# Score blocks in bursts of three PSUM buffers, with one dedicated bank left for dense tiles

**Profile.** How to read it: one execution, slowest core, us unless ns; L and a number is a source line. 1 busy time by engine, 2 the same in 40 slices (tenths; PEclk the granted TensorE clock), 3 DMA queues, 4 the chain that set the end, 5 groups by cost and what they waited for, 6 DMA issues and landing times.

```text
span 1237.4 us, 46537 instructions; the slowest of 8 cores (1222.3 to 1237.4 us)
## 1 busy us (share of the span) xinstructions
PE 1174.2 (95%) x19034; PEld 582.9 (47%) x19044; DVE 763.4 (62%) x1083; ACT 715.3 (58%) x979; POOL 388.7 (31%) x480
## 2 busy tenths in 40 slices
PE   5998999899999999999999999999998999989996
PEld 2455544444444444446655555544444444434453
DVE  0012367567785767852558475655778477776887
ACT  1344657567677777854334544557667677667221
POOL 5001215521164111541216511452116401265152
PEclk9999999999999999999999999999999999989999
DMA  9978558965423258043585626452451426722303
GB/s 135 149 235 233 118 154 194 186 190 172 173 90 110 87 165 234 18 153 113 159 268 185 180 94 230 168 148 91 173 202 53 147 87 197 266 79 87 136 3 136
DMA packets 42688, 185.56 MB, mean 150 GB/s; under 512 B 6392, under 2 KB 7024, under 8 KB 27376
## 3 DMA queue, kind: packets, MB, share of 16 engines
q0 software_dynamic: 19584, 117.45, 33.3%
q1 hardware_dynamic: 22896, 65.13, 16.3%
HBM read 173.91 MB, written 31.72 MB: 166 GB/s over the span
## 4 chain that ended last, share of the span: by engine, by line
PE 85%; DMA 5%; issue 5%; POOL 2%; DVE 1%; ACT 1%; SPq 0%; POOLq 0%; DVEq 0%; ACTq 0%
PE DB L914 54%; PE S L985 11%; PE PVb L1037 11%; PE S L914 6%; PE DB L1020 2%; PE DB L969 2%; DMA ring<-wscr 2%; DMA ring<-wq 1%; ACT P L1117 1%; DMA x<-x 1%; DMA rb<-rscr 0%; POOL krelu L1356 0%; DMA rscr<-rec 0%; POOL rbuf L1349 0%; DMA y<-x 0%
## 5 line engine op out<-in xcount | busy, mean ns | idle before, releaser
L1117 ACT ACTIVATE P<-S 128x1024 bf16<-128x1024 f32 (+3 forms) x640 | 538.4, 898 | 142.4 <-PE S L985 140.9
L914 PE MATMUL DB<-xT,ring 128*32 128x512 bf16 (+1 forms) x3304 | 208.8, 380 | 18.9 <-DMA ring<-wq 13.9
L985 PE MATMUL S<-QO,Kt 64*128 64x512 bf16 (+3 forms) x1280 | 178.8, 352 | 11.3 <-ACT P L1117 8.5
L1037 PE MATMUL PVb<-P,Vt 128*32 128x512 bf16 (+3 forms) x2560 | 178.0, 355 | 2.8 <-DVE P L1162 2.4
L1371 POOL TENSOR_TENSOR QO<-u_s,rb 128x512 bf16<-128x512 f32 x63 | 88.9, 1412 | 279.8 <-DMA rb<-rscr 278.6
L1307 POOL DMA_DIRECT2D ring<-wscr x88 | 51.2, 582 | 335.9 <-PE DB L914 251.9
L914 PEld LDWEIGHTS DB<-xT,ring 128*32 128x32 bf16 (+1 forms) x3304 | 109.1, 97 | 90.4 <-issue 26.0
L1189 DVE TENSOR_TENSOR psum<-psum,P 128x2048 bf16<-128x2048 bf16 x96 | 121.1, 1262 | 37.4 <-ACT P L1117 36.3
L1162 DVE TENSOR_TENSOR P<-P,tri_s 128x512 bf16<-128x512 bf16 x128 | 71.6, 560 | 94.5 <-ACT P L1117 94.3
L914 PE MATMUL DB<-xk,ring 128*32 128x512 bf16 (+1 forms) x1824 | 112.3, 382 | 5.3 <-issue 2.8
L914 PE MATMUL DB<-ring,QO 128*32 128x512 bf16 (+1 forms) x1807 | 111.4, 379 | 4.6 <-issue 2.9
(11 more groups left out here) (145 smaller groups left out, 1401.0 us busy)
## 6 DMA issues: line engine op xcount, KB each, us to landing
ring<-wscr POOLq DMA_DIRECT2D x88, 1024.0 KB, 6.6
rb<-rscr SPq DMA_DIRECT2D x126, 128.0 KB, 4.0
x<-x SPq DMA_DIRECT2D x28, 512.0 KB, 6.2
y<-x SPq DMA_DIRECT2D x28, 512.0 KB, 5.6
wscr<-ring SPq DMA_DIRECT2D x12, 1024.0 KB, 8.2
xT<-xt POOLq DMA_DIRECT2D x6, 1024.0 KB, 11.4
ring<-wq POOLq DMA_DIRECT2D x8, 256.0 KB, 22.5
ring<-wk POOLq DMA_DIRECT2D x8, 256.0 KB, 23.0
```

Of the source, the lines that this page charges most:

```text
L914: mi = nc.tensor.matmul(out=out[r:r + w], lhsT=lhs[:, r:r + w], rhs=rhs, start=(cch == 0), stop=(cch == NCH - 1))
L985: mi = nc.tensor.matmul(out=S[k % 2][:, 512 * hh:512 * hh + n], lhsT=Kt[r, T * t + 128 * j:T * t + 128 * j + 128], rhs=QO[g % 2][r, SPW * ...
L1037: mi = nc.tensor.matmul(out=PVb[r:r + 32, q0:SPW], lhsT=Vt[:, D * j + 128 * t + r:D * j + 128 * t + r + 32], rhs=P[:, o:o + n], start=j == ...
L1117: nc.scalar.activation(out=P[:, p0:p0 + 1024].rearrange("p (h w) -> p h w", w=512)[:, :, 0:n], in_=S[k % 2][:].rearrange("p (h w) -> p h w ...
```

**Timings so far.**

| | before |
|---|---|
| median of 3 runs (lowest to highest) | 1235.18 us (1233.79 to 1238.94) |
| span of the profiled execution (slowest core; all cores 1222.3 to 1237.4) | 1237.4 us |
| TensorE matmul (PE) busy | 1174.2 us, 95% |
| VectorE (DVE) busy | 763.4 us, 62% |
| ScalarE (ACT) busy | 715.3 us, 58% |
| GpSimd (POOL) busy | 388.7 us, 31% |
| mean granted TensorE clock, over the cores | 0.987 to 0.993 |
| PE share of the chain that ended last | 85% |
| ACT and DVE busy between 300 and 450 us | 111.6 and 108.7 of 150 us |

**Reference program.**

```python
# x: (16, 2048, 1024) f32; every weight is 1024 x 1024
q, k, v = heads(x @ Wq.T), heads(x @ Wk.T), heads(x @ Wv.T)          # 16 heads of 64
attn = softmax(q @ k.T / 8 + causal_mask)
x = layernorm(x + merge(attn @ v) @ Wo.T)
x_prev = concatenate([zeros, x[:, :-1]], axis=1)
xr = mu_r * x + (1 - mu_r) * x_prev
xk = mu_k * x + (1 - mu_k) * x_prev
x = layernorm(x + sigmoid(xr @ W_r.T) * (square(relu(xk @ W_k.T)) @ W_v.T))
```

**Change tried.**

- A score buffer now holds one **fill**: a full block, or on the diagonal blocks 0 (512 queries), 1 and 3 (384 and 128 queries, side by side), or 2 (256). A pair has 4c + 3 fills instead of 4c + 4 blocks (c = g mod 4): 576 fills on a core instead of 640 blocks.
- There are three S buffers (six banks) instead of two, and one DB bank instead of three. A dense tile may take the DB bank or an S bank that its exponential has read; the next burst waits until it is open again.
- Scores come in bursts of three fills one after the other: 192 bursts on a core. The products with V of a burst follow as a stream of their own, split where a burst crosses from one pair to the next, placed before the next burst when `plan()` finds it ready.
- Denominators are one step (N) after all products of a pair, no longer split over its last two units. A slot of P used by a diagonal fill comes free only after N.
- Masks are one instruction of 128 x 2 x 128 for each diagonal block. Sums take two slots where these lie side by side, otherwise two instructions.
- `plan()` has other assumed durations and another rule for which step goes next, and STEP_TABLE has a new order of dense tiles.

```diff
-ND = 3
-LAG = 2
+ND = 1
...
-UNITS = [(g, t, j) for g in range(G) for t in range(NPAIR) for j in range(0, 4 * (g % NSP) + 4, 2)]
+BURST = 3
+DIAG = [[(0, 0)], [(1, 0), (3, 384)], [(2, 0)]]
+FILLS = [(g, t, f) for g in range(G) for t in range(NPAIR) for f in range(4 * (g % NSP) + len(DIAG))]
...
+def slot_free(k):
+    old = k - NP
+    if old < 0:
+        return []
+    if is_full(old):
+        return [("attended", old), ("sum", sum_of(old))]
+    return [("den",) + FILLS[old][:2]]
...
-            att.append((g + 0.95 * (i - mine[0]) / len(mine), [("S", i)] + ([("P", i - LAG)] if m >= LAG else [])))
+        bursts = [mine[i:i + BURST] for i in range(0, len(mine), BURST)]
+        for b, ks in enumerate(bursts):
+            sstream.append((at_[ks[0]], ks))
...
+                pos = due - PLEAD * (due - before) * (len(groups) - i)
...
+                pstream.append((pos, steps, len(sstream) - 1))
...
+    def s_cost():
+        now, wait, ends = s.free["PE"], 0.0, []
+        switched = SWITCH.get((mode[0], "S"), 0.0)
+        for k in sstream[at["s"]][1]:
+            g, t, f = FILLS[k]
+            first = ND + 2 * (k % BURST)
+            if first in open_bank or first + 1 in open_bank:
+                return None
+            keys = [bank_reader[b] for b in (first, first + 1) if bank_reader[b]] + [("ev", ("Q", g, t))]
...
-        S = [ps(f"S{i}", 1024) for i in range(2)]
+        S = [ps(f"S{i}", 1024) for i in range(BURST)]
...
-            def scores(i):
+            def scores(k):
...
+                first = ND + 2 * (k % BURST)
+                for b in (first, first + 1):
+                    if reader.get(b):
+                        pe.wait_ge(*at[reader[b]])
+                    reader[b] = ("exp", k)
...
+                for j, d, q0, n, o in segments(k):
                     for hh in range(2):
                         r = slice(64 * hh, 64 * hh + 64)
                         mi = nc.tensor.matmul(
-                            out=S[k % 2][:, 512 * hh:512 * hh + n],
+                            out=S[k % BURST][:, 512 * hh + o:512 * hh + o + n],
...
-                if on_diagonal(i):
-                    mi = denominators(i, den_bank[g, t])
...
             def exp(k):
...
-                if k >= NP:
-                    se.wait_ge(*at["attended", (k - NP) // 2])
-                    if not on_diagonal((k - NP) // 2):
-                        se.wait_ge(*at["sum", sum_of((k - NP) // 2)])
+                for key in slot_free(k):
+                    se.wait_ge(*at[key])
```

More of the change, by code:

```diff
@@ L202, in before_in_slot, with is_full, segments, sum_of @@
     return slot_of(n) if n < len(START) + RING else n - RING
[L205 to L232, removed]
+def is_full(k):
+    g, t, f = FILLS[k]
+    return f < 4 * (g % NSP)
+def segments(k):
+    g, t, f = FILLS[k]
+    j0 = 4 * (g % NSP)
+    if f < j0:
+        return [(f, -1, 0, SPW, 0)]
+    return [(j0 + d, d, 128 * d, SPW - 128 * d, o) for d, o in DIAG[f - j0]]
+WIDTH = [sum(n for _, _, _, n, _ in segments(k)) for k in range(len(FILLS))]
+def sum_of(k):
+    f = FILLS[k][2]
+    return k - f + max(3, f | 1)
+def sum_parts(k):
+    f = FILLS[k][2]
+    starts = [k - 3, k - 1] if f == 3 else [k - 1]
+    return 1 if all(i % NP != NP - 1 for i in starts) else 2
+def masked_at(k):
+    return [o for _, d, _, _, o in segments(k) if d >= 0]
+def slot_free(k):
[5 more added lines that the diff above has]
+    return [("den",) + FILLS[old][:2]]
+LATENCY = {"ACT": 0.235, "DVE": 0.20, "POOL": 0.14, "SP": 0.1}
+PATIENCE = 0.3
+PLEAD = 0.4
+SPLITS = (0, 1, 2, 3)
+SWITCH = {("W", "S"): 0.115, ("D", "S"): 0.115, ("S", "W"): 0.12, ("S", "D"): 0.108, ("D", "W"): 0.113, ("W", "D"): 0.105}
 class Schedule:
@@ L278, in take @@
             self.dma_free = max(self.dma_free, end) + mb
[L279 removed]
+            self.finish(key, max(self.dma_free, end + (0.8 if key[0] == "spread" else 0.2)) + 2.1)
         else:
[L281 removed]
+            self.finish(key, end + LATENCY[e])
         if then:
@@ L287, in run @@
             best = None
-            for e in self.pending:
+            for e in self.ready:
                 c = self.best(e)
@@ L387, in when @@
     def when(keys):
-        if any(k not in done for k in keys):
-            return None
-        return max([0.0] + [done[k] for k in keys])
+        latest = 0.0
+        for k in keys:
+            if k not in done:
+                return None
+            if done[k] > latest:
+                latest = done[k]
+        return latest
     def dense_finished(item):
@@ L416, in dense_finished @@
             h, u = item[2:]
-            add(("oadd",) + item[1:], {"DVE": 0.7}, [mm, ("x", g, u)], prio=2 - late,
+            add(("oadd",) + item[1:], {"DVE": 0.61}, [mm, ("x", g, u)], prio=2 - late,
                 then=lambda: stats("a", g, u, h))
@@ L448, in dense_finished @@
             lasts["F"].append(item)
-            add(ev, {"DVE": 0.2 + n / 1000, "ACT": 0.18 + n / 1200}, [mm] + old, prio=2 - late)
+            add(ev, {"DVE": 0.08 + n / 960, "ACT": 0.06 + n / 1200}, [mm] + old, prio=2 - late)
             more = [("mm", GMM[g - 1])] if g else [("mm", XMM[1])]
@@ L495, in store, with scores_finished, den_finished @@
             then=(lambda: load_x(g + 1, u)) if g + 1 < LAST else None)
[L499 to L503, removed]
-        if on_diagonal(i):
[L505 to L511, removed]
-            for n in (NW - 2, NW - 1):
[L513 to L518, removed]
+    def scores_finished(k):
+        n = 2 * WIDTH[k]
+        add(("exp", k), {"ACT": 0.075 + n / 1200}, [("scores", k)] + slot_free(k), prio=1)
+        g, t, f = FILLS[k]
+        if not is_full(k):
+            add(("mask", k), {"DVE": 0.22 * len(masked_at(k))}, [("exp", k)], prio=0)
+        elif k == sum_of(k):
+            before = ([("sum", k - 2)] if f > 3 else
+                      [("den",) + divmod(NPAIR * g + t - 1, NPAIR)] if g + t else [])
+            add(("sum", k), {"DVE": 1.13 if sum_parts(k) == 1 else 1.22}, [("exp", k)] + before, prio=2.5)
+        if k == LASTFILL[LAST, 3]:
+            for n in (NW - 2, NW - 1):
+                add(("w", n), {"POOL": 0.6}, [("scores", k), ("scr",) + USES[n]], mb=3.4)
+    def den_finished(g, t):
         n = NPAIR * g + t
@@ L534, in plan @@
[L534 to L542 removed]
+        add(("scale", g, t), {"POOL": 1.3}, [("spread", g, t), ("u", g, t)], prio=3)
@@ new lines, in copy_out @@
+    def copy_out(g, t):
+        n = NPAIR * g + t
+        if n == NPAIR * G - 1:
+            return
+        old = ("scale",) + divmod(n - NU, NPAIR) if n >= NU else None
+        add(("u", g, t), copy, [("attended", LASTFILL[g, t]), old], prio=1)
+    sstream, pstream = [], []
+    for q in range(SEQS):
+        mine = [k for k, (g, t, f) in enumerate(FILLS) if g // NSP == q]
+        at_ = {}
+        for k in mine:
+            g, t, f = FILLS[k]
+            per = 4 * (g % NSP) + len(DIAG)
+            at_[k] = g + 0.95 * (t * per + f) / (NPAIR * per)
+        bursts = [mine[i:i + BURST] for i in range(0, len(mine), BURST)]
+        for b, ks in enumerate(bursts):
+            sstream.append((at_[ks[0]], ks))
+            due = at_[bursts[b + 1][0]] if b + 1 < len(bursts) else FILLS[ks[-1]][0] + 1.0
+            before = at_[ks[0]]
+            groups = [[]]
+            for k in ks:
+                if FILLS[k][2] == 0 and groups[-1]:
+                    groups.append([])
+                groups[-1].append(k)
+            for i, group in enumerate(groups):
+                pos = due - PLEAD * (due - before) * (len(groups) - i)
+                steps = []
+                for k in group:
+                    steps.append(("P", k))
+                    if LASTFILL[FILLS[k][:2]] == k:
+                        steps.append(("N", FILLS[k][:2]))
+                pstream.append((pos, steps, len(sstream) - 1))
@@ L590, in att_cost @@
             wait += max(0.0, r - now)
-            now = max(now, r) + us
-            if what == "S":
-                first, second = [n / 2400 for *_, n in blocks(i)]
-                mid = now + first
-                wait += max(0.0, (done[late] if late else 0.0) - mid)
-                now = max(mid, done[late] if late else 0.0) + second
-                ends.append((mid + 0.33, now + 0.33))
-            else:
-                ends.append((now + 0.33,))
-        return wait, now, last, ends
@@ L602, in dense_bank, with p_cost @@
-    def dense_bank(step):
-        return min(range(nbanks[0]), key=lambda b: ((when([bank_reader[b]]) or 1e9) if bank_reader[b] else 0.0, (b - turn[0]) % (ND + 4)))
+            now = max(now, r) + switched + WIDTH[k] / 2400
+            switched = 0.0
+            ends.append((("scores", k), now + 0.25))
+        return wait, now, "S", ends
+    def p_cost():
+        if pstream[at["p"]][2] >= at["s"]:
+            return None
+        now, wait, ends = s.free["PE"], 0.0, []
+        switched = SWITCH.get((mode[0], "D"), 0.0)
```

(170 more changed lines are left out.)

273 lines of the change are left out of this document (112 added, 161 removed), and 36 rows, old and new, of the table STEP_TABLE.

**After the run.** The kernel now needs 7.7% more time.

| | before | changed |
|---|---|---|
| median of the timed runs | 1237.06 us (4 runs) | 1334.16 us (4 runs) |
| ratio to before, 95% interval | | 1.077 (1.074 to 1.080) |
| span of the profiled execution, slowest core | 1237.4 us | 1330.6 us |
| PE busy; span less busy | 1174.2; 63.2 us | 1196.0; 134.6 us |
| DVE, ACT busy | 763.4, 715.3 us | 795.1, 702.0 us |

The change made the kernel 97 us slower. The prediction was 1214 us, in a range of 1196 to 1242 us. In one of the four runs of the changed kernel the cores of one die ran at a granted clock of 0.84 to 0.85 and the run took 1443.5 us; such slow runs, which some of the experiments had too, stay out of every ratio and raise the medians given here by about 3 us at most.

What follows compares the result with a forecast made beforehand. TensorE was taken to bound the kernel: 1235 us less 29 us for fewer score visits plus 10 us of waits made 1216 us, and 2 us more off gave 1214 us, range 1196 to 1242 us.

Steps and rivals of the forecast that it cites:

- TensorE bounds the kernel, and its round has no pause: Middle of the run: TensorE repeats one round of 2.81 us, from one product with V to the next, without a pause.
- A visit to the scores costs about 0.23 us, and 128 visits fewer save 29 us: Score matmuls on TensorE: 320 visits become 192 bursts; each visit costs about 0.23 us beyond its streamed columns, removing 29 us.
- Fewer exponentials relieve ScalarE a little: ScalarE: sixty-four fewer exponentials relieve it a little, though it doesn't set the end.
- The 2 us more: Lighter ScalarE and merged denominators may give 2 us more, taking the sum from 1216 to 1214 us.
- I add 10 us for such waits, spread over the bursts: TensorE waits for exponentials under tighter coupling: 10 us added, beside only 8.5 us of such waits before the change.
- The comparison that was made: ScalarE per burst: three exponentials take about 2.7 us, while a burst of full blocks comes every 4.1 us.
- Every dense tile beyond the first borrows a score bank: Dense tiles in PSUM: named as part of the tighter coupling, within the 10 us added for waits.
- The way to the other side: each burst held by 0.2 us more than assumed, 1252 us: Late exponential, mask or eviction holds each of 192 bursts 0.2 us more: 38 us extra, near 1252 us; slower had chance 0.16.

**Why the prediction was wrong.**

The main cause: a burst of three scores takes six of the eight PSUM banks, and its products are due before the next burst, so TensorE waits for exponentials, masks and evictions that have only begun. Undoing this (bursts of two in two score buffers, three dense banks, products after the next burst) took the time from 1334.2 to 1280.9 us; with the old order of dense tiles under both, it took it from 1377.1 to 1251.3 us, which is 1.2% above the kernel before. How the 97 us divide depends on the order of counting: 14 us for all that is left of the change, then 30 us for the new order of tiles and 53 us for bursts, banks and early products; or 14 us, then 126 us for these three, less 43 us for the new order of tiles.

Point by point:

- *TensorE bounds the kernel, and its round has no pause.* True: before, it was busy 95% of the span. The new pauses fit this: 92 us of counted losses stand against 93 us of span.
- *A visit to the scores costs about 0.23 us, and 128 visits fewer save 29 us.* The mechanism is right and the size too large. The turns to and from the scores fell from about 50 to 28 us (0.02 to 0.20 us surplus between the starts, in 320 and 189 visits), so a visit cost about 0.15 us. Of these 21 us half was taken back by small waits between dense matmuls and inside a burst, so that all turns and small waits fell by 10 us. The Trainium skill, "TensorEngine Tiling (Array Packing)", section "Key Properties", says that a change of tiling mode drains TensorE; the traces agree in so far as each change between the score matmuls (64 rows) and those with 32 columns cost 0.08 to 0.10 us.
- *Fewer exponentials relieve ScalarE a little.* True, and nothing came of it: busy 702.0 instead of 715.3 us, while it waited 175.0 instead of 140.9 us for scores. The 2 us more that this and the merged denominators were to give were not measured by themselves.
- *"I add 10 us for such waits, spread over the bursts."* This is the step that failed. Pauses over 0.2 us rose from 52 to 141 us, by 89 us: nine times the term. Of all its pauses the changed kernel spent 74.6 us on a PSUM bank and 23.9 us on a product's exponential or mask, or on the eviction of the bank of products. The only figure beside the term was the old kernel's 8.5 us of waits for exponentials, but that kernel had three dense banks and two units of delay before a product, the very things that the change took away. The comparison that was made, 2.7 us of exponentials within a burst's 4.1 us, showed only that ScalarE has the capacity. What counted was the delay inside the burst: three full exponentials took 2.85 us, and the dense tile between a burst and its product covers 1.7 us. A borrowed score bank then stops even that tile.
- *Every dense tile beyond the first borrows a score bank.* It was said, but no price of its own was put on it. 287 of the 528 dense tiles were placed in score banks (56 in the kernel before), and the waits for a bank were the largest part of the pauses. The one dense bank was also held by its reader's place in the fixed order: an addition behind a reciprocal, which waited for TensorE's own denominators, kept it for 16 us, from 332.5 to 348.7 us of the trace.
- *The way to the other side: each burst held by 0.2 us more than assumed, 1252 us.* The right mechanism, with the size too small: these 38 us and the 10 us of the sum make 0.25 us for each of 192 bursts, and the measured 89 us are 0.47 us for each of 189 visits to the scores.
- Left out altogether was the clock. The profiled core ran at a mean granted clock of 0.982 instead of 0.991 and lost 24.5 us to the half level instead of 11.2 us. One such fall came after a dense tile had waited 2.07 us for a borrowed bank: its 32 matmuls then took 3.59 us instead of 1.91 us. The Trainium skill, "TensorE: Matmul & The Clock Gate", section "A second HAM failure mode: psum-queue depth-cycling", describes a kernel whose engine idles briefly between groups of matmuls as it goes through PSUM banks, and whose clock falls and recovers again and again. The traces here agree in direction, 22 us at the half clock beside 52 us of pauses and 49 us beside 141 us, but not in proportion: the kernel with three dense banks and two score buffers put back had 66 us beside 109 us.

With three dense banks and two score buffers put back alone the kernel took 1325.3 us: the waits for banks fell from 75 to 24 us, but those of the products rose from 24 to 37 us, and turns and the half clock cost 27 us more. With the products made later alone it took 1337.5 us: they waited 10 us instead of 24 us, and the waits for banks rose from 75 to 86 us. The new order of dense tiles put into the kernel before cost 46 us (1285.2 us), but the changed kernel is 43 us worse without it (1377.1 us): the order of the tiles is fitted to the structure. The shorter assumed durations cost the kernel before 0.5%, and the longer ones made the changed kernel 56 us slower. What stays open: the 1.2% that remain with all of this undone weren't split between the packed diagonal, the separate step for the denominators, the smaller masks, the durations and the other rule of `plan()` for the next step; and no run separates the size of the burst from the number of dense banks. Why the longer assumed durations make the changed kernel slower is open too.

**What to carry to other kernels.**

When a change makes batches larger on the engine that sets the time, compare the delay from a batch to its first use with the independent work that stands between them, not the busy share of the engine that serves it. Buffers taken for the batch are taken from work that covers this delay, so price the slack that goes (here 89 us) beside the turns that are saved (here 21 us, of which 10 were left). And where an order of work is fixed ahead, put a structure's parts back together and not one at a time: two waits that stand in for each other make each look innocent.

**What the runs showed of the hardware that was not expected.**

- The time at the half clock is not set by the sum of the pauses alone: the changed kernel with the old assumed durations had 177 us of pauses and 141 us at the half clock, the changed kernel with the old tile order 181 us and 92 us, and the one with later products 155 us and 43 us.
- A pause of TensorE for one borrowed bank ran to 2.07 us, against a longest wait of 1.0 us of scores for an exponential in the kernel before.
